# Four 32-key tiles for attention scores, and 64-row tiles with three products for similarities, in a convolution and attention hybrid

## The diff under test

Each score matmul becomes four, each with 32 keys as its weights, in the tiling that the values use. A similarity becomes three products (high by high, high by low, low by high) per half, each in a 64-row tile of its own, with the two halves' tiles in turn; before, there were four products, low by low among them. The stacked copy `XK` goes. The small matmuls that shift the biases, and the VectorE steps that apply them, move from the last similarities of the first query chunk to the 14th similarity.

```diff
-        XK = QB[:, 0, :]
...
-                for h in range(2):
-                    half = slice(HALF * h, HALF * (h + 1))
-                    dve.wait_ge(lo_ready, 2 * NCH)
-                    dve.tensor_copy(XK[0:64, half], XHL[0:64, 0, half]).then_inc(xk_ready, 1)
-                    dve.tensor_copy(XK[64:128, half], XHL[64:128, 1, half]).then_inc(xk_ready, 1)
...
-                for h in range(2):
-                    for part in range(2):
-                        mm = pe.matmul(ps[:, 2 * s + h, 0:CH], XK[:, key0(j):key0(j) + 128],
-                                       XHL[:, part, ds(i * CH + HALF * h, CH)], start=(part == 0), stop=(part == 1))
+                terms = ((0, 0), (0, 1), (1, 0))
+                for t, (key_part, part) in enumerate(terms):
+                    for h in range(2):
+                        rows = slice(C * h, C * (h + 1))
+                        mm = pe.matmul(ps[:, 2 * s + h, 0:CH], XHL[rows, key_part, key0(j):key0(j) + 128],
+                                       XHL[rows, part, ds(i * CH + HALF * h, CH)], start=(t == 0), stop=(t == len(terms) - 1))
                 mm.then_inc(sim_ready, 1)
-                if KT - len(small) <= n < KT:
-                    pe_small_shift(pe, n - (KT - len(small)))
-                if n == KT - 1:
+                if n == SHIFT_AT:
+                    for k in range(len(small)):
+                        pe_small_shift(pe, k)
                     pe_shifts(pe)
...
+            SHIFT_AT = 13
...
-                    if n == KT - 1:
+                    if n == SHIFT_AT:
                         dve_shifts(dve)
...
+            KEY_TILE = 32
...
-                pe.matmul(ps[:, score_bank(i, n), 0:AWIDTHS[i]], KB[0:MROW + 2, h, key0(j):key0(j) + 128],
-                          QB[0:MROW + 2, h, chunk(i)], start=True, stop=True).then_inc(st_ready, 1)
+                for q in range(128 // KEY_TILE):
+                    keys = slice(key0(j) + KEY_TILE * q, key0(j) + KEY_TILE * (q + 1))
+                    mm = pe.matmul(ps[KEY_TILE * q:KEY_TILE * (q + 1), score_bank(i, n), 0:AWIDTHS[i]], KB[0:MROW + 2, h, keys],
+                                   QB[0:MROW + 2, h, chunk(i)], start=True, stop=True)
+                mm.then_inc(st_ready, 1)
```

More of the change, by code:

```diff
@@ L176, in build @@
             isem(n) for n in ("gsq_ready", "nrm_ready", "nclip_ready", "nsd_ready", "ninv_ready", "xn_ready")]
-        dup_ready, hi_ready, lo_ready, xk_ready = isem("dup_ready"), isem("hi_ready"), isem("lo_ready"), isem("xk_ready")
+        dup_ready, hi_ready, lo_ready = isem("dup_ready"), isem("hi_ready"), isem("lo_ready")
         t_ready, t_copied = isem("t_ready"), isem("t_copied")
```

## The program it belongs to

```python
# similarity layer, x after a group norm
t = x @ W                                  # 64 -> 64 channels
xn = x * rsqrt(max(sum(x * x), 1e-12))     # unit vectors per token
sim = relu(xn @ xn.T) ** 2                 # 3136 x 3136
y = sim @ t

# attention, 4 heads of 16
scores = (q @ k.T) * 16 ** -0.5            # 3136 x 3136 per head
attn = softmax(scores + relative_bias)
o = attn @ v
```

## Where the time went without the edit

| What | Value |
|---|---|
| Time, median of 3 runs | 1026.86 us (1026.18 to 1028.16) |
| The profiled execution | 1027.23 us, span 1025.4 us on the slowest core |
| Busy: TensorE, VectorE, ScalarE | 936.2, 703.9, 670.1 us |
| Similarity stage | similarity matmuls start from 35.2 to 183.2 us |
| Attention stage | scores start from 276.9 to 732.6 us |
| TensorE busy from 350 to 720 us | 353.1 of 370 us |
| VectorE, row maxima (L696) | 343 x 1088 ns |
| ScalarE, exponentials (L978) | 700 x 545 ns |
| Granted TensorE clock, 275 to 350 us | 0.81 of full speed |

### Its profile

How to read it: one execution, slowest core, us unless ns; L and a number is a source line. 1 busy time by engine, 2 the same in 40 slices (tenths; PEclk the granted TensorE clock), 3 DMA queues, 4 the chain that set the end, 5 groups by cost and what they waited for, 6 DMA issues and landing times. The chain is left out here.

```text
span 1025.4 us, 14423 instructions; the slowest of 8 cores (1020.5 to 1025.4 us)
## 1 busy us (share of the span) xinstructions
PE 936.2 (91%) x5460; PEld 339.1 (33%) x5460; DVE 703.9 (69%) x932; ACT 670.1 (65%) x1286; POOL 165.6 (16%) x125
## 2 busy tenths in 40 slices
PE   4999999898598999999999999999999498899998
PEld 3444444443333222222222222222245244233333
DVE  3776666427698898887887888830159826877775
ACT  3645555776356667777777787789874187555564
POOL 0577000006000000000000000000108201233443
PEclk9999999998789799999999999999999699999999
DMA  7000000001700000000000000000000000000000
GB/s 197 1 1 1 1 1 1 0 1 30 159 1 1 1 1 1 1 2 1 1 1 1 2 1 1 1 1 1 1 0 1 0 1 1 1 6 10 6 6 10
DMA packets 10373, 11.59 MB, mean 11 GB/s; under 512 B 7904, under 2 KB 8736, under 8 KB 10144
## 3 DMA queue, kind: packets, MB, share of 16 engines
q1 hardware_dynamic: 9632, 8.41, 3.6%
q0 software_dynamic: 384, 1.61, 0.7%
q10 hardware_dynamic: 288, 0.66, 0.2%
HBM read 5.05 MB, written 0.80 MB: 6 GB/s over the span
## 5 line engine op out<-in xcount | busy, mean ns | idle before, releaser
L978 ACT ACTIVATE PR<-ps 128x512 f32<-128x512 f32 (+2 forms) x700 | 337.6, 545 | 111.2 <-PE ps L941 107.9
L696 DVE TENSOR_REDUCE pmx<-ps 128x2 f32<-128x896 f32 x343 | 357.4, 1088 | 65.6 <-PE ps L684 60.5
L941 PE MATMUL ps<-QB,KB 98*128 98x512 f16 (+2 forms) x700 | 197.5, 365 | 18.0 <-DMA KB<-G 8.5
L913 PE MATMUL ps<-PR,V 128*32 128x512 f32 (+2 forms) x1400 | 169.7, 559 | 0.0
L442 DVE TENSOR_TENSOR PR<-PR 128x784 f32<-128x784 f32 x100 | 99.8, 1040 | 49.4 <-ACT PR L532 49.4
L941 PEld LDWEIGHTS ps<-QB,KB 98*128 98x128 f16 x700 | 56.8, 98 | 224.8 <-ACT PR L978 159.9
L532 ACT ACTIVATE PR<-ps 128x784 f32<-128x784 f32 x100 | 77.4, 822 | 72.1 <-PE ps L407 72.1
L684 PE MATMUL ps<-G,hall 64*128 64x448 f16 x560 | 91.9, 363 | 9.9 <-DVE pmx L696 9.7
L1185 ACT ACTIVATE PR<-ps 128x448 f32<-128x448 f32 x112 | 61.0, 546 | 50.4 <-PE ps L1135 49.5
L1216 DVE TENSOR_TENSOR PR<-PR,ps 128x448 f32<-128x448 f32 x112 | 69.2, 620 | 33.2 <-ACT PR L1185 33.2
L1459 POOL TENSOR_SCALAR X<-X,par 128x392 f32<-128x392 f32 x4 | 5.1, 1285 | 478.7 <-POOLq L887 478.7
(11 more groups left out here) (219 smaller groups left out, 953.2 us busy)
## 6 DMA issues: line engine op xcount, KB each, us to landing
QB<-Z SPq DMA_DIRECT2D x8, 196.0 KB, 6.5
KB<-G SPq DMA_DIRECT2D x8, 196.0 KB, 8.5
KB<-in_w_e SPq DMA_DIRECT2D x2, 512.0 KB, 7.8
xt<-in_x SPq DMA_DIRECT2D x2, 392.0 KB, 7.2
KB<-XHL POOLq DMA_DIRECT2D x4, 196.0 KB, 6.5
QB<-XHL POOLq DMA_DIRECT2D x4, 196.0 KB, 8.9
out<-V SPq DMA_DIRECT2D x7, 112.0 KB, 2.0
tab<-in_tables ACTq DMA_DIRECT2D x1, 576.0 KB, 4.2
```

The costliest lines, as they stand in the source:

```text
L696: dve.tensor_reduce(pmx[:, 2 * n:2 * n + 2, kc:kc + 1], ps[:, 3 + 2 * (g % 2):5 + 2 * (g % 2), 0:QC], AX.X, ALU.max).then_inc(max_read[g % ...
L913: mm = pe.matmul(ps[32 * h:32 * h + 32, 7, 0:w], V[:, k, 32 * h:32 * h + 32], PR[:, k % PV_SLOTS, h, 0:w], start=(k == 0), stop=(k == KT - 1))
L941: pe.matmul(ps[:, score_bank(i, n), 0:AWIDTHS[i]], KB[0:MROW + 2, h, key0(j):key0(j) + 128], QB[0:MROW + 2, h, chunk(i)], start=True, stop ...
L978: act.activation(PR[:, j % PV_SLOTS, h, 0:AWIDTHS[i]], ps[:, score_bank(i, n), 0:AWIDTHS[i]], ACT.Exp).then_inc(exp_ready, 1)
```

## Expected

TensorE was taken to set the pace of both changed stages; 1026.9 - 16.6 (similarity) - 1 (shifts) - 12 (attention) + 3 (first chunk) = about 1000 us, 984 to 1015 in eight cases of ten.

## Timing with the edit

The kernel now needs 2.4% less time.

The changed kernel takes 1001.86 us (median of 4 runs, 1000.98 to 1004.44), beside 1027.51 us for the kernel before on the same chip: ratio 0.9755, 95% interval 0.9731 to 0.9779. That is 25.7 us less, and the measured time lies within the forecast of 1000 us (984 to 1015). The two stages did not share it as forecast. In some executions the cores of one die show a lower granted clock and end later; these are left out, and where fewer than four others remain, their times are given singly.

The account below looks back on a forecast made before the run.

Parts of the forecast that it names:

- Similarity, forecast 16.6 us on the path: Similarity stage: six matmul steps for eight take 0.33 us off each of 50 pairs, 16.6 us, all on the path.
- Earlier bias shifts, forecast to give 1 us: Bias shifts moved earlier than the last similarities of the first query chunk: give about 1 us.
- The removed copies, forecast to give nothing: VectorE's copies, removed: they end before TensorE's and ScalarE's last work of their block, so give about nothing.
- Attention, forecast 12 us less and 3 us more, so 9 us: Attention stage: lost changes of tiling save 12 us in query chunks 1 to 5; the first chunk adds 3 us.
- the full 16 us of its sum: Attention, 125 key tiles of query chunks 1 to 5: 0.105 us per avoided change of tiling, 16 us.
- the 4 us that the forecast then took off for the added weight loads: Attention: 12 us taken in place of 16, since each score now brings four weight loads.
- 3 us for the first chunk: Attention, first query chunk: scores and maxima shared a tiling and no longer do, 3 us added.
- The last chunk, said to stay: Attention, last query chunk: held by ScalarE's exponentials, so its time stays.
- The strongest way to slower: Attention: unhidden loads or issue cost 0.1 us on 700 scores, 70 us, about 1070 us; chance of slower 0.05.

## Afterwards

### Why the prediction was right, and where its steps were wrong

The main cause of the 25.7 us is that TensorE, which sets the pace in both stages, has less to do in each step. Attention gives 15 us of it, because scores and values now have one tiling: with the scores' four 32-key tiles alone the kernel took 1012.06 us against 1027. The similarity stage gives the other 10 us, because its stream of matmuls is a quarter shorter: with the fourth product, low by low, added again its stage went from 137.6 to 149.6 us and the kernel took 1014 to 1015 us.

The total came out 2 us from the forecast, but two parts of the sum were mis-sized in opposite directions, 7 us each (17.6 us forecast for the similarities with the shifts, 10.3 measured; 9 for attention, 15.6 measured), and cancelled. That it came so near is luck.

**Similarity, forecast 16.6 us on the path: the step is right, the size of the stage's gain was not.** The forecast took 0.33 us off each pair of similarities, and the pair went from 2.90 to 2.57 us. With the fourth product in the same 64-row tiles it was 2.90 again. The forecast then took it for granted that all 50 pairs run at that pace. Fifty pairs of 2.57 us are 128.5 us, and the stage took 137.6. Before, fifty of 2.90 us are 145, and it took 147.9. By this measure 9 us are lost where 3 were. About 4 of these 6 us lie at the bias shifts, told below, and 2 at the place where GpSimd makes the low parts of the expert weights in 4.67 us. There VectorE's square of about 1 us does not end until that subtraction has, before (4.84 us) as after (4.83), and the two pairs around it took 5.2 us too long before and 7.1 after. TensorE waited 3.9 us where it had waited 2.1, and behind the wait its granted clock was 0.50 for 5 us, where it had been 0.66 (slowest cores). The shorter stream by itself hardly lengthens the wait: with the shifts back in their old place the longest was 2.1 us again. With zeros in place of the subtraction the stage took 131.4 us.

The Trainium skill, on the page SBUF — State Buffer, section SBUF: two separate sides, says that VectorE and GpSimd share a pair of ports under an exclusive lock, held for a whole instruction, and that a VectorE operation with two SBUF inputs needs it against a GpSimd operation that reads SBUF. The trace agrees: the square ended 0.83 us after the subtraction's end at 65.26 and released TensorE at 66.14 us, and where GpSimd only filled with zeros, the square beside it ended before the filling did.

**Earlier bias shifts, forecast to give 1 us: they gave nothing that shows in the time, and they are the larger part of what the similarity stage missed.** In the kernel before, two shift matmuls cost a pair 0.25 us. In one bunch the shifts hold TensorE for 3.1 us, the clock behind them was 0.73, and the two pairs there took 4.8 us too long. The old place is hardly better with the new stream. Put back among the last similarities of the first query chunk, two shift matmuls cost a pair 0.73 us, the stage took 135.8 us instead of 137.6, and the kernel 1002.44 us instead of 1001.86, the same within the noise. The shift matmuls use a 128x128 tile, which the similarities had before and no longer have; that they cost more for this reason fits what a change of tiling costs, but no run shows it by itself. With the subtraction out of the way, the bunch cost 1.2 us in the stage and 998.88 against 995.15 us in all.

**The removed copies, forecast to give nothing: right.** The first similarity starts at 35.2 us on the slowest core with the copies and without.

**Attention, forecast 12 us less and 3 us more, so 9 us: the mechanism is right, the size too small.** The forecast read 0.105 us for leaving a tiling. From the values to a score it was 0.12 to 0.14 us that went (1.00 to 0.88 or 0.86), and 0.09 from scores straight to the values (0.75 to 0.66). That is what the full 16 us of its sum needed, and the five chunks that the sum was for, the second to the sixth, took 16.7 us less together (middle of 8 cores). The step that failed is the 4 us that the forecast then took off for the added weight loads, for these cost almost nothing: from a score to the maxima it went from 0.32 to 0.34 us, with four loads in place of one. It also added 3 us for the first chunk, where scores and maxima now differ in tiling; that chunk went from 49.3 to 51.0 us (middle of 8 cores), so 1.7 of the 3. The last chunk, said to stay, went from 53.3 to 51.5 us.

That it is the shared tiling, and not small tiles as such, is shown by two tiles of 64 keys: from values to score it was 1.00 us again and a chunk of 512 queries took 72.27 us against 68.6. The Trainium skill, on the page TensorEngine Tiling (Array Packing), section Tiling Modes, says that changing the tiling mode, not just the tile, drains TensorE. The trace agrees, with the 0.09 to 0.14 us that each avoided change gave.

**The strongest way to slower, weight loads or issue of four tiles not hidden, 70 us: it did not come.** Three scores of four tiles each take 0.66 us before the values, 0.22 each, where a score of one tile streamed for 0.215.

### What to carry to other kernels

Where an engine alternates between kinds of matmuls, read from start to start what each change of tiling costs, and bring neighbours into one tiling if the stream stays as long: here 0.12 us a key tile, 15 us in all. A saving per step that is multiplied by the number of steps holds only where the steps are steady, so look first for the spots where they are not: where another engine holds the chain (here two pairs lost 7.1 us at the same hold that had cost two pairs 5.2), and where other small matmuls stand between the steps (here 0.73 us a pair for 0.25, once the steps had another tiling). A tiling is to be timed in every stage that uses it, for a cut of the same matmul into halves made this kernel slower than no cut at all.

### What the runs showed of the hardware that was not expected

Four 32-column fp16 tiles, each with 98 rows of weights of its own and 512 columns, let the next matmul start 0.02 us later than one 128-column tile does (0.34 for 0.32 us), though they bring four loads and four matmuls.

With 64-key tiles the first query chunk (192 columns a score) ran at a granted clock of 0.50 for all of 55 us with TensorE busy for 54.78 of them. Before it, TensorE was held up by the scatter of queries and keys in every kernel here; with 32-key tiles the clock in that chunk was 0.92. Which feature of the 64-key scores keeps the clock low stays open.

A GpSimd subtraction of 4.67 us stretched one VectorE square from about 1 us to 4.83, and in the changed kernel it cost a stage that TensorE paces 6 us; with GpSimd's filling with zeros, 1.81 us at the same place, TensorE's waits came to 0.3 us on the slowest core.
